# A graph layer pair on one core: the softmax begun three steps sooner, its carries found by scans on transposed values, its weights inverted in pieces in the last stage

**Trace summary.** How to read it: one execution, slowest core, us unless ns; L and a number is a source line. 1 busy time by engine, 2 the same in 40 slices (tenths; PEclk the granted TensorE clock), 3 DMA queues, 4 the chain that set the end, 5 groups by cost and what they waited for, 6 DMA issues and landing times.

```text
span 1210.8 us, 24806 instructions
## 1 busy us (share of the span) xinstructions
PE 1066.3 (88%) x6666; PEld 847.5 (70%) x6666; DVE 955.9 (79%) x3619; ACT 813.4 (67%) x3392; POOL 791.0 (65%) x834
## 2 busy tenths in 40 slices
PE   2899999998999999997899999999689999999960
PEld 1888888887888888886777777777455555555540
DVE  6577778777888888886888888886888988888850
ACT  0455555554776776765788888889657778777760
POOL 6677777775667666632777777772025777667775
PEclk9999999999999999999999999999889999999995
DMA  2366656654777777766677777776459999999750
GB/s 81 102 171 173 171 166 160 177 163 126 237 227 236 227 238 230 229 211 202 199 219 238 227 227 235 227 218 207 157 167 299 286 283 282 286 279 288 230 179 31
DMA packets 191165, 250.89 MB, mean 207 GB/s; under 512 B 29267, under 2 KB 99553, under 8 KB 191028
## 3 DMA queue, kind: packets, MB, share of 16 engines
q1 hardware_dynamic: 164308, 210.22, 54.9%
q0 software_dynamic: 26720, 39.10, 13.3%
HBM read 144.30 MB, written 117.91 MB: 217 GB/s over the span
## 4 chain that ended last, share of the span: by engine, by line
DVE 30%; PE 28%; ACT 20%; issue 13%; POOL 5%; DMA 2%; SPq 0%; DVEq 0%; POOLq 0%; ACTq 0%
ACT squares L1118 10%; PE bank L878 8%; ACT squares_e L1118 4%; PE bank L864 3%; DVE rows L1885 3%; DVE delta L1600 3%; DVE rows L1875 3%; DVE out_st L1460 2%; DVE x_t L1439 2%; ACT root_z L1133 2%; ACT rows L1272 2%; PE bank L903 2%; PE bank L919 2%; PE bank L909 2%; POOL out L813 2%
## 5 line engine op out<-in xcount | busy, mean ns | idle before, releaser
L878 PE MATMUL bank<-w_yz,x_t 128*128 128x256 f32 x1568 | 404.9, 388 | 15.5 <-DVE out_st L1460 6.1
L1118 ACT ACTIVATE squares<-bank 128x256 bf16<-128x256 f32 (+1 forms) x784 | 290.1, 377 | 69.8 <-PE bank L880 69.3
L878 PEld LDWEIGHTS bank<-w_yz,x_t 128*128 128x128 f32 x1568 | 271.4, 193 | 68.7 <-issue 13.8
L764 POOL DMA_INDIRECT rows<-h_rows,q_i x196 | 196.8, 1004 | 94.1 <-issue 89.5
L799 POOL DMA_INDIRECT out<-rows,dst_inner x196 | 190.3, 971 | 92.1 <-issue 56.9
L721 POOL DMA_INDIRECT ring<-in_x,heads_all x196 | 187.1, 955 | 87.2 <-issue 49.0
L721 POOL DMA_INDIRECT ring<-in_x,src_i x196 | 185.6, 947 | 69.1 <-issue 64.4
L1460 DVE TENSOR_TENSOR out_st<-bank,s_z 128x256 f32<-128x256 f32 x382 | 162.1, 424 | 13.4 <-DVE s_z L1455 0.2
L1118 ACT ACTIVATION_READ_ACCUMULATOR squares<-bank 128x1 f32 (+1 forms) x784 | 157.6, 201 | 0.0
L1455 DVE RECIPROCAL s_z<-root_z 128x2 f32<-128x2 f32 x382 | 62.2, 163 | 97.5 <-ACT root_z L1133 92.4
L864 PEld LDWEIGHTS bank<-ident,x_in 128*128 128x128 f32 (+1 forms) x784 | 91.2, 142 | 66.3 <-issue 58.8
(11 more groups left out here) (310 smaller groups left out, 2165.9 us busy)
## 6 DMA issues: line engine op xcount, KB each, us to landing
x_in<-in_x SPq DMA_DIRECT2D x195, 256.0 KB
out<-out_st SPq DMA_DIRECT2D x195, 256.0 KB, 2.9
src_rows<-delta SPq DMA_DIRECT2D x49, 264.0 KB
rows<-src_rows SPq DMA_DIRECT2D x49, 264.0 KB
h_rows<-delta SPq DMA_DIRECT2D x49, 264.0 KB
node_rows<-node SPq DMA_DIRECT2D x49, 256.0 KB
ring<-node_rows SPq DMA_DIRECT2D x49, 256.0 KB, 4.2
sum_rows<-rows SPq DMA_DIRECT2D x49, 256.0 KB, 3.5
```

Of the source, the lines that this page charges most:

```text
L764: pool.indirect_dma_start(rows[:, t, :], None, h_rows.rearrange("p (t c) -> (p t) c", c=HA), bass.IndirectOffsetOnAxis(ap=q_i[:, t:t + 1], ...
L878: pe.matmul(bank[0:parts, b, j * 256:j * 256 + 256], x_t[:, k % 2, r:r + parts], w_yz[:, :], start=j == 0, stop=True, skip_group_check=True)
L1118: return nc.scalar.activation(squares_to, in_, ACT.Square, scale=float(D) ** -0.5, accum_out=out1)
```

**Old kernel.**

| | us |
|---|---|
| median of 3 runs | 1214.46 |
| the profiled execution's own time | 1212.48 |
| its span in the profile | 1210.8 |
| PE busy | 1066.3 (88%) |
| VectorE (DVE) busy | 955.9 (79%) |
| ScalarE (ACT) busy | 813.4 (67%) |
| GpSimd (POOL) busy | 791.0 (65%) |

**Task.**

```python
# layer 1: x = layernorm(x + concat(x, segment_sum(concat(x[src], x[dst]) @ W_msg + b_msg, dst)) @ W_upd + b_upd)
# layer 2: src, dst with one self loop per node appended
h = (x @ W.T).reshape(n, H, HD)
alpha = leaky_relu(sum(h * att_src, -1)[src] + sum(h * att_dst, -1)[dst], 0.2)
m = segment_max(alpha, dst)
e = exp(alpha - m[dst])
e = e / segment_sum(e, dst)[dst]
out = segment_sum(h[src] * (e[:, :, None] + 1.0), dst)
x = layernorm(x + out)
```

**Modification.** Stage C has 46 steps and the softmax has 4 dense groups, so 14 groups instead of 7 come behind stage D; their results alternate between two pairs of PSUM banks. The alphas of the last three steps are formed at once behind stage C. The running maximum is scanned in four pieces, three of them within stage C. The last and first maxima of the partitions are transposed to 4 rows of 128, scanned forward and backward, and transposed back as starting values. The sum of a destination is scanned forward and spread backward by a scan with max; its two carries come from one pair of matmuls. Then only the first 8 steps' sums are completed and inverted; the other pieces (16, 16 and 9 steps) are completed and inverted within stage D, one operation group a step, and multiplied with the exponentials where they were copied before. The node rows that are kept aside grow from 2,944 to 3,584. In the diff, lines taken out of the softmax proper are left out.

```diff
-LEVELS = ((0, 108, 123), (12, 112, 123), (28, 112, 124), (37, 120, 124))
-LATE_N = (2048, 896)
+LEVELS = ((0, 104, 123), (3, 105, 123), (19, 112, 123), (28, 112, 124), (46, 120, 124))
+LATE_N = (2688, 896)
...
-    A_N, B_N, G_N, S_N = 17, 19, 2, 5
+    A_N, B_N, G_N, S_N = 17, 19, 2, 4
+    C_STEPS = 46
...
-    S0 = C0 + 2 * NV
+    S0 = C0 + 2 * C_STEPS
     D0 = S0 + S_N
     D_DENSE = 48
     POST_N = NG - D0 - D_DENSE
-    assert D_DENSE < NV and POST_N == 7
+    assert D_DENSE < NV and POST_N == 14
...
-            for v in range(NV):
+            for v in range(C_STEPS):
...
-            return YZ_BANK + 4 if C0 <= g[0] < S0 and (g[0] - C0) % 2 == 1 else YZ_BANK
+            n = g[0]
+            return YZ_BANK + 4 if C0 <= n < D0 and (n - C0) % 2 == 1 or n >= NG - POST_N and (n - NG + POST_N) % 2 == 1 else YZ_BANK
...
-        W_FROM, W_STEPS = 2, 16
+        W_STARTS = (0, 8, 24, 40)
...
+        def w_chunk(c):
+            return W_STARTS[c] * ST, (W_STARTS + (NV,))[c + 1] * ST
...
+                if n == NG - POST_N + 1:
+                    pe.wait_ge(fin_made, NV - 1)
+                for half in halves:
...
-            make_yz(between[0])
-            soft_matmul(SOFT_MAX, ones_f[:, :], rest, bank[:, 1, :])
+            pe.wait_ge(soft_dve, SOFT_EDGES)
+            pe.transpose(bank[0:H, 4, 0:P], f_max[:, :], ident[:, :])
+            pe.transpose(bank[0:H, 4, P:2 * P], node_a[:, H:2 * H, T - 1], ident[:, :]).then_inc(soft_pe, 1)
+            make_yz(between[0], (0,))
+            pe.wait_ge(soft_dve, SOFT_TURNED)
+            pe.transpose(bank[:, 5, 0:H], going_up[0:H, 0:P], ident[0:H, 0:H])
+            pe.transpose(bank[:, 5, H:2 * H], going_down[0:H, 1:P + 1], ident[0:H, 0:H]).then_inc(soft_pe, 1)
+            make_yz(between[0], (1,))
             transpose_x(between[2])
             make_yz(between[1])
             transpose_x(between[3])
-            soft_matmul(SOFT_BACK2, back_from[:, :], hA[:, :, 0], bank[:, 4, 0:H])
+            pe.wait_ge(soft_dve, SOFT_SUMS)
+            pe.matmul(bank[:, 5, 2 * H:3 * H], carry_from[:, :], hD[:, :, T - 1], start=True, stop=True)
+            pe.matmul(bank[:, 5, 3 * H:4 * H], back_from[:, :], hA[:, :, 0], start=True, stop=True).then_inc(soft_pe, 1)
             make_yz(between[2])
-            soft_matmul(SOFT_SUM, carry_from[:, :], hA[:, :, T - 1], bank[:, 5, 0:H])
-            transpose_x(between[4])
             make_yz(between[3])
-            soft_matmul(SOFT_BACK3, back_from[:, :], hA[:, :, 0], bank[:, 6, 0:H])
-            make_yz(between[4])
...
+                soft(v_.tensor_tensor(joins[:, 1:P], first_t[:, 1:P], final_t[:, 0:P - 1], ALU.is_equal))
+                v_.tensor_tensor(pen_up[:, :], joins[:, 0:P], whole_t[:, :], ALU.mult)
+                v_.tensor_scalar(gate[:, :], gate[:, :], -BIG, None, ALU.add)
+                soft(v_.tensor_tensor(pen_down[:, :], joins[:, 1:P + 1], whole_t[:, :], ALU.mult))
+                v_.tensor_scalar(pen_up[:, :], pen_up[:, :], BIG, -BIG, ALU.mult, ALU.add)
+                soft(v_.tensor_scalar(pen_down[:, :], pen_down[:, :], BIG, -BIG, ALU.mult, ALU.add))
...
+            def running_max(a, b):
+                dve.wait_ge(alpha_made, 3 * (b // ST) if b < T else 3 * C_STEPS + 3)
+                for h in range(H):
+                    last = v_.tensor_tensor_scan(run_max[:, h, a:b], pen_same[:, a:b], hE[:, h, a:b],
+                                                 -BIG if a == 0 else run_max[:, h, a - 1:a], ALU.add, ALU.max)
+                soft(last)
...
+            def first_max(k, a, b):
+                firsts = x1_t[:, 0:H * (b - a)].rearrange("p (h t) -> p h t", h=H)
+                soft(v_.tensor_tensor(firsts, run_max[:, :, a:b],
+                                      pen_first[:, a:b].rearrange("p (u t) -> p u t", u=1).to_broadcast([P, H, b - a]), ALU.add))
+                soft(v_.tensor_reduce(f_part[:, k, :], firsts, AX.X, ALU.max))
...
+                if v == 3:
+                    spread_joins()
+                if v == 20:
+                    running_max(0, 64)
+                if v == 36:
+                    running_max(64, 128)
+                if v == 37:
+                    first_max(0, 0, 128)
+                if v == C_STEPS - 1:
+                    running_max(128, C_STEPS * ST)
+                    first_max(1, 128, C_STEPS * ST)
...
+            rest_t = bass.ds(C_STEPS * ST, T - C_STEPS * ST)
+            for v in range(C_STEPS, NV):
+                dve.wait_ge(ds_landed[v % 4], 16 * ST * (v // 4 + 1))
+            v_.tensor_tensor(hD[:, :, rest_t], rows[:, rest_t, D:HA].rearrange("p t h -> p h t"), hA[:, :, rest_t], ALU.add
+                             ).then_inc(alpha_made, 1)
+            dve.wait_ge(alpha_made, 3 * C_STEPS + 1)
+            v_.scalar_tensor_tensor(hD[:, :, rest_t], hD[:, :, rest_t], SLOPE, hD[:, :, rest_t], ALU.mult, ALU.max
+                                    ).then_inc(alpha_made, 1)
+            dve.wait_ge(alpha_made, 3 * C_STEPS + 2)
+            v_.tensor_tensor(hE[:, :, rest_t], hC[:, :, rest_t], hD[:, :, rest_t], ALU.max).then_inc(alpha_made, 1)
+            running_max(C_STEPS * ST, T)
+            first_max(2, C_STEPS * ST, T)
+            soft(v_.tensor_reduce(f_max[:, :], f_part[:, :, :].rearrange("p k h -> p h k"), AX.X, ALU.max), wait=False)
+            assert chain["soft"] == SOFT_EDGES
             finish_dense(LAST_C)
+            dve.wait_ge(soft_pe, 2)
+            v_.tensor_tensor_scan(going_up[:, 1:P + 1], pen_up[:, :], bank[0:H, 4, P:2 * P], -BIG, ALU.add, ALU.max)
+            soft(v_.tensor_tensor_scan(going_down[:, 0:P][:, ::-1], pen_down[:, ::-1], bank[0:H, 4, 0:P][:, ::-1], -BIG,
+                                       ALU.add, ALU.max), wait=False)
+            assert chain["soft"] == SOFT_TURNED
+            dve.wait_ge(soft_pe, 3)
+            v_.tensor_scalar(carry8[:, 0:H], bank[:, 5, 0:H], gate[:, :], None, ALU.add)
+            soft(v_.tensor_copy(carry8[:, H:2 * H], bank[:, 5, H:2 * H]))
+            for h in range(H):
+                last = v_.tensor_tensor_scan(hA[:, h, ::-1], pen_inner[:, ::-1], run_max[:, h, ::-1], carry8[:, H + h:H + h + 1],
+                                             ALU.add, ALU.max)
+            soft(last)
+            scale_of(between[0])
+            for h in range(H):
+                last = v_.scalar_tensor_tensor(hA[:, h, :], pen_first, carry8[:, h:h + 1], hA[:, h, :], ALU.add, ALU.max)
+            soft(last)
+            soft(v_.tensor_tensor(heads(hB), heads(hD), heads(hA), ALU.subtract), wait=False)
+            assert chain["soft"] == SOFT_EXP
+            soft(v_.tensor_tensor(heads(hC), heads(hC), heads(hA), ALU.subtract), wait=False)
+            assert chain["soft"] == SOFT_EXP2
             dve.wait_ge(soft_dve, chain["soft"])
...
+            dve.wait_ge(soft_act, 1)
             for h in range(H):
...
+                last = v_.tensor_tensor_scan(hA[:, h, :], same[:, :], hB[:, h, :], 0.0, ALU.mult, ALU.add)
             soft(last)
+            dve.wait_ge(soft_act, 2)
+            soft(v_.tensor_tensor(heads(hD), heads(hA), heads(hC), ALU.add))
             for h in range(H):
...
+                last = v_.tensor_tensor_scan(hA[:, h, ::-1], not_last[:, ::-1], hD[:, h, ::-1], 0.0, ALU.mult, ALU.max)
             soft(last, wait=False)
...
+            assert chain["soft"] == SOFT_SUMS
             scale_of(between[1])
             dve.wait_ge(soft_dve, chain["soft"])
...
             dve.wait_ge(soft_pe, 4)
...
+            soft(v_.tensor_copy(carry8[:, :], bank[:, 5, 2 * H:4 * H]))
             assert chain["soft"] == SOFT_W
...
+            def add_sums(c, mask, first_head):
+                a, b = w_chunk(c)
+                dve.wait_ge(soft_dve, chain["soft"])
+                for h in range(H):
+                    k = first_head + h
+                    last = v_.scalar_tensor_tensor(hA[:, h, a:b], mask[:, a:b], carry8[:, k:k + 1], hA[:, h, a:b],
+                                                   ALU.mult, ALU.add)
+                soft(last, wait=False)
+            def invert_sums(c, heads_now):
+                a, b = w_chunk(c)
+                dve.wait_ge(soft_dve, chain["soft"])
+                soft(v_.reciprocal(hA[:, heads_now, a:b], hA[:, heads_now, a:b]), wait=False)
+            def prepare_weights(v):
+                for c, v0 in enumerate(W_STARTS[1:], 1):
+                    if v == v0 - 6:
+                        add_sums(c, in_first, 0)
+                    if v == v0 - 5:
+                        add_sums(c, in_tail, H)
+                    if v == v0 - 4:
+                        invert_sums(c, slice(0, 2))
+                    if v == v0 - 3:
+                        invert_sums(c, slice(2, H))
+            add_sums(0, in_first, 0)
+            add_sums(0, in_tail, H)
+            invert_sums(0, slice(0, H))
...
-                soft(v_.tensor_tensor(heads(hB), self_w.rearrange("p t h -> p h t"), bc(first_end), ALU.mult))
```

(121 more changed lines are left out.)

5 lines of the change are left out of this document (removed).

**Forecast.** It took the softmax's VectorE chain, then stage D's pace, then GpSimd's scatters as bounds. Terms -15.8 - 12 + 3 + 6.4 = -18.4 us gave about 1196 us, set to 1194, range 1184 to 1206.

**After the run.** About level: a run takes 0.17% less time than it did.

The changed kernel takes 1213.12 us (median of 20 runs, 1210.67 to 1214.18) beside 1214.68 us of the kernel before in the same comparison: a ratio of 0.9983 with a 95% interval of 0.9977 to 0.9989. The gain is clear of the noise but small, 1.6 us; 20 us were forecast.

A forecast was written before the change was run, and what follows sets the result against it.

The forecast's parts named there:

- The softmax's start and length: Between stage C and stage D: softmax 15.8 us sooner from three fewer steps, and 25 us long instead of 36.9, a gain of 12.
- The 14 groups behind stage D should just finish under the scatters: End of the kernel: the dense groups moved behind stage D finish while GpSimd still scatters; no time was added for them.
- An estimated 3 us: Stage D: inverting and completing pieces on busy VectorE will not all fit in the dozen steps concerned, costing 3 us.
- Five more scatters, 6.4 us: End of the kernel: kept rows need five more GpSimd scatters at 1.28 us each, costing 6.4 us.
- how the kernel could end slower: Stage D and end: VectorE limits every step, over 0.6 us lost in each of 49, late groups hold scatters; near 1220 us.

**Why the prediction was wrong.**

The prediction said 1194 us with a range of 1184 to 1206; measured are 1213.12 us beside 1214.68, a ratio of 0.9983 (0.9977 to 0.9989). The direction held, the size did not. That a gain was left at all is luck: it is what remains of some 26 us won and about as much lost.

The main cause: nearly all that the early start and the shorter softmax gained was given back behind them. Stage D begins 25.8 us sooner (its first weighting at 860.07 instead of 885.89 us), but it runs 11.4 us longer, then GpSimd waits 10.0 us for a dense group that used to be done by then, and five more scatters of kept rows cost 5.8 us. The forecast had 3 us for the longer stage D, 6.4 us for the scatters and nothing for the wait.

**The softmax's start and length: held within 2 us together.** Forecast was a start of stage D 28 us sooner, from three steps of 5.26 us and a softmax 12 us shorter. Measured are 12.6 and 13.3 us, 25.8 us for the start of stage D. The first is short because stage C's remaining steps took 3.2 us more in all, 2.0 us of it where pieces of the running maximum were put among them.

**"The 14 groups behind stage D should just finish under the scatters": the step that failed.** The sentence looked at the last group, and for that one it holds: it was stored at 1183.86 us, and the scatters that need it began at 1191.69. But the rows kept aside are scattered in two regions, and the first of them waits already for dense group 187 (they count from 0 to 195), because its partitions overwrite rows of that group. With seven groups behind stage D, 187 belonged to stage D; with 14 it is the sixth behind it, and GpSimd stood 10.0 us, a term that the sum put at nothing. So each step taken from stage C, 5.26 us, moved two dense groups to where they are waited for, and most of what the earlier start won was lost there. With stage C of 48 steps instead of 46, so with two of the three steps given back and all else as changed, this wait was gone and the kernel took 1214.32 us (ratio 0.9991, 0.9982 to 1.0001), within about 0.1% of the changed kernel; had the early start kept its worth, giving two steps back would have cost 10.5 us. With the kept rows of before as well (23 scatters) it took 1207.45 us (ratio 0.9939, 0.9918 to 0.9961): the better of the measured kernels begins its softmax later and scatters less. No run has the early start with 23 scatters. About 4 us of the wait were the order of one queue: group 187's load was issued at 1146.08 us, behind 16 transfers of kept rows, though its buffer was free some 10 us before, and TensorE, idle 3.38 us for it, then ran at a granted clock of 0.50 for some 5 us. With the loads of groups 186 and 187 put ahead of those transfers the wait fell to 5.8 us and the kernel took 1209.15 us (ratio 0.9947). The Trainium skill states in "Trainium Kernel Development and Optimization" (Key Constraints) that all queues' transfers run on the same 16 engines and issuing from several saves only the issue time. The trace fits the first half: the load landed 5.61 us after its issue, while the share of the 16 engines stood at 1.01 (1148 to 1152 us); no run put the load on another queue.

**"An estimated 3 us" for the pieces in stage D: mis-sized.** The pieces are the parts of the softmax's sums that are completed and inverted only within stage D. The estimate let most of this work vanish in VectorE's idle time, 12% of stage D. It did not: operations of 0.86 to 0.94 us made most of their steps about 0.65 us longer. A likely reason, read from the program and not tested, is that a step hands its rows on from VectorE to TensorE and ScalarE and back, so that an operation put into VectorE's order delays all behind it, though the engine idles elsewhere. With the completing and inverting of the second to fourth piece left out, first to last weighting took 262.5 us instead of 269.2, and the kernel 1206.44 us (ratio 0.9931): the term is 6.8 us and not 3. The Trainium skill's "VectorE: DVE Perf Modes" (section "First, the fixed hardware budget") describes the reciprocal as an iterative divide with a repeat count of 8; the trace agrees that it is dear, 1.27 us for 196 columns, 6.5 ns each, beside 0.97 us for 784 columns, 1.2 ns each, in a subtraction.

**Not foreseen: the first steps of stage D.** Another 4.6 us are lost before its tenth step, also without the pieces, 3.7 us of them in the second and third step. There TensorE waits 2.56 us once for a dense group's output while ScalarE still works on the groups left from the softmax. That the one causes the other is read from the trace only; no run took those groups away, and this cause stays open.

**Five more scatters, 6.4 us: held,** with 5.8 us from first to last (35.0 instead of 29.2 us).

The prediction also named how the kernel could end slower: every step of stage D longer by over 0.6 us and the late groups holding the last scatters. Both came to pass in part, the longer steps in twelve of 49 (6.8 us) and the wait for a late group (10.0 us), and with the first steps of stage D (4.6 us) and the five scatters (5.8 us) they came to about the 25.8 us gained.

**What to carry to other kernels.**

Work that is moved out of the way of a chain is not saved: ask who will wait for it where it lands, and find the first of the moved pieces that somebody needs, not the last. Where engines hand each step on in a ring, as in stage D here, price an added operation at most of its length (0.65 of 0.86 to 0.94 us), whatever the busy share leaves over. When a queue serves two consumers, read the order of its issues at the place where a new wait appears.

**What the runs showed of the hardware.**

- A scan of VectorE over 12 columns takes 0.67/4 = 0.17 us and one over 196 columns 1.94/4 = 0.49 us, so a short scan costs more for each column: the four heads' running maximum took 0.86 + 1.07 + 1.00 + 0.67 = 3.60 us in four pieces beside 1.94 us for a whole scan, but only the last 0.67 us came behind the last alpha. Two scans on 4 partitions and 128 columns took 0.40 and 0.38 us and replaced matrix products of 512 columns and wide passes.
- A step of stage D with an added 0.86 to 0.94 us on VectorE grew by 0.64 to 0.65 us (6.26, 5.73 and 6.24 beside 5.61, 5.08 and 5.60), so 0.2 to 0.3 us of it fell into idle time; one grew by 0.33 us (5.76 beside 5.43).
- GpSimd's scatters of kept rows, 128 rows each, keep a pace of 1.28 us, 0.98 busy and 0.30 between, in every one of the traces; only the first two and one or two in the middle take longer.
- After TensorE had idled 3.38 us for a load, its granted clock was 0.50 (1.2 GHz) from 1152 to 1157 us, and four multiplies took 1.91 us instead of 1.03. In the run with the two loads issued first this wait was gone, and the clock stayed at 1.00 from 1148 to 1157 us.
